# Attention layer with a small feed-forward on eight cores: squares of Q and K in steps of their own, softmax sums in three bursts a run

### What does this kernel compute?

```python
# x: (4, 4096, 1024); 16 heads of 64; 64 small blocks of 16 hidden units
h = layernorm(x) * gamma + beta
q, k, v = split(h @ w_qkv + b_qkv)             # (4, 16, 4096, 64) each
attn = softmax(q @ k.T / sqrt(64))             # over 4096 keys
a = (attn @ v) @ w_out + b_out
x = layernorm(x + (x + a))
s = x @ Win + bin_
g = einsum('btmh,mh->btm', relu(s[..., None] * W1 + b1), W2) + b2
x = layernorm(x + g @ Wout + bout)
```

### What was edited?

The squares of Q and K are no longer computed right behind the evacuation of the last Q or K part that they need, but in steps 21, 23 and 37 of the 48 of a pair. One addition of P moves from step 5 to step 6 of a run. The bound units B0 to B3 move from steps 12, 22, 33 and 35 of a pair to steps 23, 26, 39 and 42; `negB` follows B3 by five steps and no longer by six. From run 21 on, the sums are computed in steps 6, 12 and 0 of a run (12, 12 and 8 key blocks), and the units of the tail are laid out over the 13 other steps.

```diff
-ADD_AT = {1: 1, 2: 2, 3: 3, 4: 4, 5: 5, 9: 6, ...
+ADD_AT = {1: 1, 2: 2, 3: 3, 4: 4, 6: 5, 9: 6, ...
+SQUARES_AT = {RUN + 5: 0, RUN + 7: 1, 2 * RUN + 5: 2}
...
-        order += q + k[:2] + b[:1] + k[2:10] + b[1:2] + k[10:] + v[:2] + b[2:3] + v[2:3] + b[3:] + v[3:]
+        order += (q + k[:12] + b[:1] + k[12:13] + b[1:2] + k[13:] + v[:8] + b[2:3]
+                  + v[8:9] + b[3:] + v[9:])
     return {8 * (i // 7) + 1 + i % 7: u for i, u in enumerate(order)}
...
-    own = OWN_SUMS[n] if it < SHARED else range(8 * n, 8 * n + 8)
+    own = OWN_SUMS[n] if it < SHARED else range(12 * n, min(12 * n + 12, NKT))
...
-    return 1 if it < SHARED else 3
+    return 1 if it < SHARED else 2
...
+def sums_step(D):
+    if D <= BUSY:
+        return D % 8 == 0
+    return D % RUN in (0, 6, 12)
...
-    rows = """O0 -- O0, O0 -- O0, O0 -- O0, O0 O0 --,
-        O1 T0 T0, O1 -- O1, T0 T0 S0, H0 O1 H0, H0 O1 H0, H0 O1 H0, H0 H0 G0, F0 O1 F0,
...
+    rows = """O0 -- O0 -- O0  -- O0 -- O0 --  O0 -- O0,
+        -- O0 T0 T0 O1  -- O1 -- O1 T0  T0 S0 H0,
+        O1 H0 H0 O1 H0  H0 O1 H0 H0 O1  H0 G0 F0,
...
-    if D % 4 == 0:
-        return ("Z", (D - 4) // RUN, (D - 4) % RUN // 4)
+    if sums_step(D):
+        return ("Z", (D - 1) // RUN, {6: 0, 12: 1, 0: 2}[D % RUN])
...
-        if heavy(D) and len(late) == 2 and D % 4 != 3 and not heavy(D + 1):
+        if heavy(D) and len(late) == 2 and not sums_step(D + 1) and not heavy(D + 1):
             continue
-        n = 2 if len(late) == 4 and D % 4 and unit_at(D) is not None else 0
+        n = 2 if len(late) == 4 and not sums_step(D) and unit_at(D) is not None else 0
...
-                            if n in (7, 15):
-                                squares(p, (n + 1) // 8)
...
-                            if n == 7:
-                                squares(p, 0)
...
+                        if D < BUSY and D % DSTEPS in SQUARES_AT:
+                            squares(D // DSTEPS + 1, SQUARES_AT[D % DSTEPS])
                         if D < BUSY and D % RUN in ADD_AT:
                             accumulate(D // RUN, ADD_AT[D % RUN])
...
-                        if D - 6 in MAXIMA:
-                            negB(MAXIMA[D - 6])
-                    read_sums(NIT - 1, 3)
+                        if D - 5 in MAXIMA:
+                            negB(MAXIMA[D - 5])
+                    read_sums(NIT - 1, 2)
```

More of the change, by code:

```diff
@@ L32 @@
 ADDED = (0, 1, 2, 3, 4, 5, 16, 17, 18, 19, 20, 21)
-ADD_AT = {1: 1, 2: 2, 3: 3, 4: 4, 5: 5, 9: 6, 10: 7, 11: 8, 12: 9, 13: 10, 14: 11}
+ADD_AT = {1: 1, 2: 2, 3: 3, 4: 4, 6: 5, 9: 6, 10: 7, 11: 8, 12: 9, 13: 10, 14: 11}
 def chain_cuts(widths):
@@ L107, in key_blocks @@
     return [NKT * it + kt for kt in own]
 def last_sums(it):
-    return 1 if it < SHARED else 3
+    return 1 if it < SHARED else 2
 def added(it):
     return (len(ADDED) - 1) * (it + 1)
+def sums_step(D):
+    if D <= BUSY:
+        return D % 8 == 0
+    return D % RUN in (0, 6, 12)
 def tail_units():
-    rows = """O0 -- O0, O0 -- O0, O0 -- O0, O0 O0 --,
-        O1 T0 T0, O1 -- O1, T0 T0 S0, H0 O1 H0, H0 O1 H0, H0 O1 H0, H0 H0 G0, F0 O1 F0,
-        F0 O1 F0, F0 -- F0, F0 T1 F0, T1 T1 T1, S1 H1 H1, H1 O2 H1, H1 O2 H1, H1 O2 H1,
-        G1 O2 F1, O2 F1 F1, O2 F1 F1, O2 F1 F1, O2 F1 --, T2 T2 --, -- T2 T2, S2 H2 H2,
-        H2 H2 H2, H2 H2 H2, G2 F2 F2, F2 F2 F2, F2 F2 P3, F2 P3 P3, P3 P3 P3, P3 P3 --"""
@@ L129, in tail_units @@
-    u, count = {}, {}
[L130 to L136, removed]
+    rows = """O0 -- O0 -- O0  -- O0 -- O0 --  O0 -- O0,
+        -- O0 T0 T0 O1  -- O1 -- O1 T0  T0 S0 H0,
+        O1 H0 H0 O1 H0  H0 O1 H0 H0 O1  H0 G0 F0,
+        O1 F0 F0 F0 --  F0 F0 F0 F0 T1  T1 T1 T1,
+        S1 H1 H1 O2 H1  H1 H1 O2 H1 H1  H1 G1 O2,
+        F1 O2 F1 F1 O2  F1 F1 O2 F1 F1  O2 F1 O2,
+        -- -- T2 T2 --  -- -- -- -- T2  T2 S2 H2,
+        H2 H2 H2 H2 H2  H2 H2 G2 F2 F2  F2 F2 F2,
+        F2 F2 F2 P3 P3  P3 P3 P3 P3 P3  P3 -- --"""
@@ L137, in tail_units @@
+    u, count = {}, {}
+    slots = [D for D in range(TAIL0, TOTAL) if not sums_step(D)]
+    for D, name in zip(slots, rows.replace(",", " ").split()):
+        if name == "--":
+            continue
+        n = count[name] = count.get(name, -1) + 1
+        u[D] = (name[0], int(name[1])) + ((n // 2, n % 2) if name[0] in "OFP" else (n, 0))
     return u
@@ L213, in heavy @@
 def heavy(D):
-    return D >= TAIL0 and D % 4 != 0 and D in TAIL and TAIL[D][0] in "OSGP"
+    return D in TAIL and TAIL[D][0] in "OSGP"
 def weigh_steps():
```

### What does the profiler show before the change?

How to read it: one execution, slowest core, us unless ns; L and a number is a source line. 1 busy time by engine, 2 the same in 40 slices (tenths; PEclk the granted TensorE clock), 3 DMA queues, 4 the chain that set the end, 5 groups by cost and what they waited for, 6 DMA issues and landing times.

```text
span 1243.1 us, 36814 instructions; the slowest of 8 cores (1232.8 to 1243.1 us)
## 1 busy us (share of the span) xinstructions
PE 1098.0 (88%) x14514; PEld 541.1 (44%) x14514; DVE 791.2 (64%) x1224; ACT 1130.4 (91%) x1216; POOL 145.1 (12%) x131
## 2 busy tenths in 40 slices
PE   1888999999999999999999999987899989988863
PEld 1565455445555544544554555431343323332331
DVE  6874776676776677777677677633454555654565
ACT  3677999999999999999999999999999999999953
POOL 3750000000000000000000000002221104213200
PEclk9998999999999999999999999999999999999986
DMA  8743003100300300400220000007402125235101
GB/s 236 237 127 94 3 11 78 38 11 12 104 11 12 104 3 12 104 11 11 33 82 11 12 11 11 12 2 161 96 10 80 53 87 161 78 130 161 44 35 68
DMA packets 50577, 79.53 MB, mean 64 GB/s; under 512 B 30444, under 2 KB 30700, under 8 KB 47336
## 3 DMA queue, kind: packets, MB, share of 16 engines
q0 software_dynamic: 14496, 49.30, 14.3%
q1 hardware_dynamic: 35624, 27.77, 8.3%
q10 hardware_dynamic: 288, 0.10, 0.0%
HBM read 64.71 MB, written 21.35 MB: 69 GB/s over the span
## 4 chain that ended last, share of the span: by engine, by line
PE 67%; ACT 14%; issue 11%; DVE 5%; DMA 2%; POOL 1%; DVEq 0%; ACTq 0%; SPq 0%; POOLq 0%
PE banks_ps L1443 18%; PE banks_ps L1468 13%; ACT PT_sb L1220 13%; PE banks_ps L1294 11%; PE banks_ps L1307 9%; PE banks_ps L1417 7%; PE banks_ps L1480 4%; DMA PT_sb<-x 2%; DVE kT_sb L800 1%; ACT xhq_sb L1127 1%; PE banks_ps L1425 1%; PE banks_ps L1520 1%; PE banks_ps L1445 1%; DVE zacc_sb L820 1%; DVE pvs_sb L848 1%
## 5 line engine op out<-in xcount | busy, mean ns | idle before, releaser
L1220 ACT ACTIVATE PT_sb<-banks_ps,negB_sb 128x1024 bf16<-128x1024 f32 x1024 | 1046.1, 1143 | 36.4 <-PE banks_ps L1445 34.5
L1468 PE MATMUL banks_ps<-PT_sb,v_sb 128*64 128x512 bf16 (+1 forms) x2476 | 313.8, 382 | 5.9 <-DVE pvs_sb L848 5.9
L841 DVE TENSOR_TENSOR attnT_sb<-attnT_sb,PT_sb 128x1024 f32<-128x1024 f32 x210 | 255.3, 1215 | 0.5
L1443 PE MATMUL banks_ps<-qT_sb,kT_sb 64*128 64x512 bf16 x768 | 231.1, 381 | 24.5 <-ACT PT_sb L1220 23.0
L1445 PE MATMUL banks_ps<-qT_sb,kT_sb 64*128 64x512 bf16 x768 | 232.6, 383 | 0.0
L1294 PE MATMUL banks_ps<-xhq_sb,wq_sb 128*64 128x256 bf16 (+1 forms) x2880 | 204.7, 285 | 14.8 <-DVE kT_sb L800 10.3
L1294 PEld LDWEIGHTS banks_ps<-xhq_sb,wq_sb 128*64 128x64 bf16 x2880 | 146.7, 110 | 99.2 <-issue 92.0
L1307 PE MATMUL banks_ps<-wq_sb,xhq_sb 128*64 128x128 bf16 x4096 | 135.9, 221 | 10.7 <-DVE v_sb L798 4.6
L1307 PEld LDWEIGHTS banks_ps<-wq_sb,xhq_sb 128*64 128x64 bf16 x4096 | 119.3, 110 | 56.1 <-issue 55.3
L1468 PEld LDWEIGHTS banks_ps<-PT_sb,v_sb 128*64 128x64 bf16 (+1 forms) x2476 | 104.1, 105 | 62.8 <-issue 36.5
L1443 PEld LDWEIGHTS banks_ps<-qT_sb,kT_sb 64*128 64x128 bf16 x768 | 44.2, 93 | 186.7 <-issue 186.4
(11 more groups left out here) (136 smaller groups left out, 892.5 us busy)
## 6 DMA issues: line engine op xcount, KB each, us to landing
PT_sb<-x SPq DMA_DIRECT2D x32, 512.0 KB, 6.6
xhq_sb<-x POOLq DMA_DIRECT2D x16, 512.0 KB, 6.1
zb_sb<-rd SPq DMA_DIRECT2D x62, 128.0 KB, 3.0
wq_sb<-wqkv POOLq DMA_DIRECT2D x24, 256.0 KB, 6.8
kv<-kT_sb POOLq DMA_DIRECT2D x6, 1024.0 KB, 10.1
kv<-v_sb POOLq DMA_DIRECT2D x6, 1024.0 KB, 12.5
kT_sb<-kv POOLq DMA_DIRECT2D x6, 1024.0 KB, 6.3
v_sb<-kv POOLq DMA_DIRECT2D x6, 1024.0 KB, 9.1
```

The source lines that it names most:

```text
L841: v.tensor_tensor(added_sums(it), added_sums(it), exps(i), op=ALU.add).then_inc(v_acc)
L1220: s.activation(out=PT_sb[:, (i % 16) * 1024:(i % 16) * 1024 + 1024], in_=score_ps[:, (i % 3) * 1024:(i % 3) * 1024 + 1024], func=AF.Exp, b ...
L1443: t.matmul(score_ps[:, o:o + 512], kT_sb[0:64, k0:k0 + 128], q[0:64, :], start=True, stop=True)
L1468: ins = t.matmul(pv_ps[c:c + w, :], v_sb[:, vc + c:vc + c + w], PT_sb[:, o:o + 512], start=a, stop=b, skip_group_check=True)
```

### How long did it take before?

| what | before |
| --- | --- |
| median of 3 runs (lowest to highest) | 1242.69 us (1242.33 to 1245.92) |
| profiled execution, its span on the slowest core | 1244.65 us, 1243.1 us |
| busy: PE, ACT, DVE, POOL | 88%, 91%, 64%, 12% |
| exponentials (L1220), 1024 | 1046.1 us busy |
| additions of P on DVE (L841), 210 | 255.3 us busy |
| chain that ended last, by engine | PE 67%, ACT 14%, issue 11%, DVE 5% |
| 150 to 800 us: ACT waited for scores | 22.3 us, 58 times |
| 150 to 800 us: PE waited for the K evacuation (L800), for the V evacuation (L798) | 8.9 us, 12 times; 4.6 us, 7 times |

### What was predicted before the run?

Until run 21 ScalarE's exponentials set the pace, with TensorE nearly as full. From 1242.7 us, minus 12 for squares, plus 19 for late negB, minus 2 for the tail, gave 1247.7, say 1247 us, range 1236 to 1257.

### Did it help?

Run time went up by 2.0%.

| | before | after |
| --- | --- | --- |
| time, median | 1244.2 us (1242.3 to 1245.9) | 1269.5 us (1269.47 to 1270.02) |
| ratio, with its 95% interval | | 1.0205 (1.0181 to 1.0229) |
| span of the slowest core in the profile | 1243.1 us | 1268.4 us |

The kernel is 2.05% slower, some 25 us.

What follows compares the result with a forecast made beforehand.

Steps and rivals of the forecast that it cites:

- The main cause: At each of 7 pair changes, late negB delays the next pair's exponentials, losing 2.5 to 3 us each, about 19 us.
- the tail: Eleven Z steps less and 0.69 us of VectorE less in each, same matmuls: a small gain, 1 to 2 us.
- the squares: 21 clashes of squares with P additions cost about 0.6 us each; nearly all of about 12 us comes back.
- a poorly placed heavy unit: In the tail, a heavy unit poorly placed next to a burst could take back the gain of 1 to 2 us.

Runs made afterwards that it cites:

- run 21: Not a follow-up kernel: the stretch of steps 336 to 352 within one execution; 32.9 us in the kernel before, 34.8 us in the changed kernel.
- run 22: Not a follow-up kernel: the stretch of steps 352 to 368 within one execution; 32.9 us in the kernel before, 36.8 us in the changed kernel.
- run 27: Not a follow-up kernel: the stretch of steps 432 to 448 within one execution; 33.6 us in the kernel before, 39.6 us in the changed kernel.

### Why was the prediction wrong?

The forecast was slower, 1247 us with a range of 1236 to 1257, some 4 us above the kernel before; it became 1269.5 us, 25 us above it. The main cause was seen but priced too low, at 19 us and not 28, and the tail had the wrong sign, 2 us gained and not 13 lost.

**Main cause: `negB`, the exponent's bias, came too late.** The new order puts it into the last step of a pair, behind an evacuation and `finish` (VectorE's scaling of a run's output by its sums), and every exponential of the next pair needs it. The prediction read 3.0 us of delay from the rows before, charged 2.5 to 3 us at each of 7 pairs, and reckoned 19 us. The trace after has exactly seven waits of ScalarE for it, 3.0 us each, 20.9 us together. With `negB` alone moved to an earlier place in the changed kernel, the time fell from 1269.5 to 1241.7 us: 27.8 us, more than the whole loss.

**Mis-sized: what the wait drags behind it.** The term had only the wait. TensorE, fed by ScalarE, was idle for 2.83 us in it, and behind 28 of the 56 such gaps (eight cores, seven changes of pair) its granted clock then fell to 0.50 (1.2 GHz) for about 3 us, just where a burst of softmax sums with f32 matmuls stood; there ScalarE waited 1.5 to 1.9 us more for scores. With `negB` just as late but 12 useless matmuls in the gap, the clock stayed at 1.00 behind all 56 and the kernel took 1260.0 us. So about 18 of the 27.8 us are the waits, near the 19 of the forecast, and about 9.5 the clock, part of them in the runs behind the last pair. Why the same gap lowers the clock at one change and not at another is open. The Trainium skill, "TensorE: Matmul & The Clock Gate", Part 1, says that a hardware monitor sets this clock by how busy TensorE has lately been, between 1.2 and 2.4 GHz; these traces agree, with 0.50 behind half of the gaps and 1.00 behind all of them once they are filled.

**Right: the squares.** The prediction took 0.6 us for each of 21 clashes between squares and an addition, 12 us in all. The two kernels that share the new tail and have `negB` in time, with the squares at their old and at their new places, took 1256.1 and 1241.7 us: 14.4 us. The bounds and one addition moved with the squares there, but the mechanism is seen in the traces: TensorE's 20 waits for a late evacuation, 14.2 us before, are gone.

**Wrong step: the tail.** The prediction held that with the same matmuls, eleven bursts less and only 9.8 us of waits to win, the new layout gains 1 to 2 us. The new tail alone made the kernel before 12.9 us slower, 1256.1 us. That there was little to win was right; what could be lost was not looked at, although the prediction itself named a poorly placed heavy unit. Three stretches of 16 steps, called runs 21, 22 and 27, show it; with the new tail alone they took 33.4, 35.1 and 39.6 us on the mean of the cores, and 32.9, 32.9 and 33.6 us in the kernel before:

- Run 27. The first output-projection unit of the third block of rows stands two steps earlier, and GpSimd has not yet added x and the bias for it. VectorE waits 4.91 us, TensorE and ScalarE with it. With the first of these units moved three slots later and the second one slot, the new tail alone took 1249.4 and not 1256.1 us.
- Run 21. Between two bursts that now lie six steps apart TensorE has only scores and PV products, busy 2.15 of 3 us on one core, and on some cores the clock sinks to 0.5 ahead of the next burst, which holds up ScalarE by 1.6 us each time. With extra matmuls in these steps the run took 32.2 us on every core, where it had taken up to 35.4. The kernel before lost some time to the clock there too (31.9 to 33.7 us, at a clock of 1.00 on two cores only), so the new tail adds only 0.5 us on the mean of the cores, though up to 3.5 us on one.
- Run 22. VectorE's work ahead of the last read of the sums, `finish` among it, now overlaps an addition on GpSimd on most cores: where `finish` is hit it multiplies for 2.83 us and not 0.69, and TensorE waits up to 3.20 us for the bank that VectorE has yet to read. Where it waited 2.9 us or more the run took 35.6 to 35.9 us in the kernel with filled steps, where it waited 1.0 us or less 32.9 to 33.6. This was read from the traces and not tried by itself. Extra matmuls in the light steps do not touch this wait, and added to the kernel with the later output-projection units they brought no time, 1249.3 against 1249.4 us. The Trainium skill, "SBUF — State Buffer", section "Who interferes with whom", says that a VectorE instruction with two SBUF inputs contends with a GpSimd instruction that reads SBUF; both operations here are of that kind, and the trace agrees.

The other runs of the tail took 2.7 us more together (274.8 against 272.1 us, in the new tail alone as in the changed kernel); what makes them so is open.

### What carries over to other kernels?

When a small result is moved, look for its first reader, and count from the reader's start in the trace of before what stands ahead of it on its engine; 0.15 us of work cost 27.8 us here. A gap that starves TensorE can cost more than its length, because the clock behind it can be halved (here behind half of the gaps, 1.5 to 1.9 us more each time); so a late operand just ahead of a heavy burst stands in a bad place, and equal matmuls in fewer, larger bursts leave light stretches that can do the same, as in run 21. A layout of units must be laid against the engines that feed it, GpSimd's operands too, not only against the sum of TensorE's work.

### What did the runs show of the hardware?

- A gap of 2.83 us in TensorE's work was followed by a granted clock of 0.50, from about a microsecond after work had resumed and for about 3 us, at 28 of 56 changes of pair; at the other 28 it stayed at 1.00. With the gap filled by twelve matmuls of 512 columns (2.75 us) it stayed at 1.00 at all 56.
- The clock also fell without a full stop: with TensorE at 2.15 busy of 3 us it was 0.73 in that stretch, on some cores of an execution and not on others. With the same stretch filled to 2.97 of 3 it stayed at 1.00.
- A VectorE multiplication of 128x512 f32 from two SBUF tiles took 0.69 us alone and 2.83 us when a GpSimd addition of 128x1024 f32 had begun before it; that addition took 3.32 us.
